# Expert results that are gated in the expert phase and added into the residual in DRAM, with the low weights made on VectorE

**Trace summary.** One profiled execution on the slowest core, in us unless ns is written; L12 is line 12 of the kernel. 1 busy time (PEld: TensorE's weight loads), 2 busy tenths in 40 slices (PEclk: granted clock), 3 DMA queues, 4 the chain that ended last, 5 costly groups with the idle time before them and its releaser, 6 DMA issues. The chain is left out here.

```text
span 1743.7 us, 29049 instructions
## 1 busy us (share of the span) xinstructions
PE 1389.5 (80%) x7752; PEld 1108.5 (64%) x7752; DVE 1058.7 (61%) x3083; ACT 767.6 (44%) x1148; POOL 918.9 (53%) x823
## 2 busy tenths in 40 slices
PE   3666488888559999999956888888489999999930
PEld 2334366776458888888843565656368888888830
DVE  5999667777534555554535688785445545545536
ACT  4565365555134443443325666664043443443300
POOL 4665226666645666666641246454545666565620
PEclk9788799999679999999987899896589999999975
DMA  4000001111144444444312112100244444444327
GB/s 133 1 0 0 6 9 36 36 35 35 67 152 127 138 141 126 133 144 131 124 40 59 39 49 72 56 31 32 86 152 128 131 143 126 127 145 130 110 72 226
DMA packets 117167, 153.71 MB, mean 88 GB/s; under 512 B 27014, under 2 KB 76188, under 8 KB 117106
## 3 DMA queue, kind: packets, MB, share of 16 engines
q1 hardware_dynamic: 98498, 117.99, 22.6%
q0 software_dynamic: 18176, 33.88, 5.6%
q10 hardware_dynamic: 432, 1.13, 0.2%
HBM read 110.11 MB, written 46.47 MB: 90 GB/s over the span
## 5 line engine op out<-in xcount | busy, mean ns | idle before, releaser
L952 POOL DMA_INDIRECT expert_results<-experts_y_tm,experts_places x312 | 305.0, 977 | 311.1 <-DVE experts_y_tm L1059 235.7
L1026 ACT ACTIVATE experts_gelu<-bank,experts_b_bg 128x512 f32<-128x512 f32 x312 | 214.4, 688 | 459.8 <-PE bank L974 455.9
L997 PEld LDWEIGHTS bank<-experts_w_down,experts_hidden 128*128 128x128 f32 x2496 | 290.4, 192 | 9.5 <-issue 2.7
L997 PE MATMUL bank<-experts_w_down,experts_hidden 128*128 128x128 f32 x2496 | 291.2, 275 | 1.9 <-issue 1.9
L1049 DVE SCALAR_TENSOR_TENSOR experts_hidden<-bank,experts_b_bg,experts_gelu 128x512 f32<-128x512 f32 x312 | 226.4, 745 | 102.1 <-ACT experts_gelu L1026 97.1
L972 PE MATMUL bank<-experts_x_high,experts_w_up_high 128*128 128x512 f32 x624 | 263.5, 422 | 23.4 <-DVE experts_hidden L1049 23.1
L973 PE MATMUL bank<-experts_x_low,experts_w_up_high 128*128 128x512 f32 x624 | 248.6, 398 | 0.0
L974 PE MATMUL bank<-experts_x_high,experts_w_up_low 128*128 128x512 f32 x624 | 248.3, 398 | 0.0
L945 POOL TENSOR_TENSOR experts_w_up_low<-experts_w_up,experts_w_up_high 128x1024 fp32r<-128x1024 f32 x78 | 185.4, 2377 | 35.3 <-ACT experts_w_up_high L1016 34.7
L1068 DVE TENSOR_TENSOR experts_places<-experts_to_second,experts_token_first 128x4 uint32<-128x4 f32 x78 | 59.4, 762 | 216.6 <-DMA expert_results<-experts_y_tm,experts_places 216.4
L659 POOL DMA_INDIRECT expert_rows_in<-cmix_r_normed,cmix_slot_lists x128 | 129.5, 1012 | 72.8 <-DVE cmix_slot_lists L761 36.5
(11 more groups left out here) (274 smaller groups left out, 2510.5 us busy)
## 6 DMA issues: line engine op xcount, KB each, us to landing
experts_w_up<-in_moe_up SPq DMA_DIRECT2D x78, 512.0 KB, 4.5
experts_w_down<-in_moe_down SPq DMA_DIRECT2D x78, 320.0 KB, 2.9
experts_x_tm<-expert_rows_in SPq DMA_DIRECT2D x78, 260.0 KB, 3.9
attn_y_rows<-expert_results SPq DMA_DIRECT2D x32, 256.0 KB
fin_y_rows<-expert_results SPq DMA_DIRECT2D x32, 256.0 KB, 3.1
expert_results<-experts_y_tm,experts_places POOLq DMA_INDIRECT x312, 3.4
expert_rows_in<-filler_rows SPq DMA_DIRECT2D x18, 260.0 KB, 2.6
residual<-in_x SPq DMA_DIRECT2D x16, 256.0 KB, 2.9
```

The source lines that it names most:

```text
L952: pool.indirect_dma_start(ys, bass.IndirectOffsetOnAxis(ap=ids[b][:, j:j + 1], axis=0), yt[b][:, j, :], None, bounds_check=2 * TOKENS - 1, ...
L997: last = pe.matmul(psY[b][:, j * P:(j + 1) * P], hd[b][:, c, j * P:(j + 1) * P], wd[b][:, c * P:(c + 1) * P], start=c == 0, stop=c == HID - 1)
L1026: act.activation(gl[c % 2][:], psG[c % 2][:], ACT.Gelu, bias=bu[b][:, HID + c:HID + c + 1]).then_inc(gelu_done, 1)
```

**Old kernel.**

| what | us or share |
|---|---|
| time, median of 3 runs | 1746.7 |
| span of the profiled execution | 1743.7 |
| TensorE matmul busy | 1389.5 (80%) |
| VectorE busy | 1058.7 (61%) |
| ScalarE busy | 767.6 (44%) |
| GpSimd busy | 918.9 (53%) |
| GpSimd, low weights (128x1024), 78 times | 185.4 busy, 2377 ns each |
| GpSimd, scatter of results, 312 DMAs | 305.0 busy, 977 ns each |
| VectorE before `places`, idle, released by the scatter's DMA | 216.4 |
| TensorE in 500 to 860 us (first expert phase) | 349.07 of 360 busy, granted clock 0.99 |
| TensorE in 1700 to 1744 us (last phase) | 0 busy, DMA share 0.77 |

**Computes.**

```python
x = x + attn_a(layernorm(x))            # time mix, channel mix
x = x + moe(layernorm(x))               # experts1
x = x + attn_b(layernorm(x))            # linear attention
x = x + moe(layernorm(x))               # experts2

def moe(x):
    probs = softmax(x @ router_w.T)
    token_probs, probs_idx = top_k(probs, 2)
    gates = sum(token_probs[..., None] * one_hot(probs_idx, 8), -2)
    for e in range(8):
        h = gelu(x @ wg[e].T + bg[e]) * (x @ w1[e].T + b1[e])      # 128 -> 512
        acc += (h @ w2[e].T + b2[e]) * gates[..., e]               # 512 -> 128
    return acc
```

**Change tried.** The residual is written to DRAM at the end of channel mix and of attention (`residual_rows`, and for the second time directly the output). A row of the table now carries the token number, the first expert and both gates; a filler row has a dump place behind the tokens and gates of zero. In the expert phase VectorE adds the bias, multiplies by the gate and hands the rows to an indirect DMA that adds them into the residual in DRAM. Since a token can occur in two experts but only once in one, GpSimd waits for the scatter of the tile before only where the expert changes; `tile_landed` holds the semaphore value to wait for, made in `plan`. The low weights are made by VectorE, as the last of its parts, in place of GpSimd. Attention loads the residual back, the gated additions there are gone, and so is the last phase.

```diff
+ROWW = P + 4
+R_TOKEN, R_FIRST, R_GATE = P, P + 1, P + 2
+RES_ROWS = TOKENS + ROWS
...
+def store_x(sp, m, res, x_updated, stored):
+
+    def part(i, b, h):
+        sp.wait_ge(x_updated, i + 1)
+        sp.dma_start(rows_of(res, i), tiles(m.X, i)).then_inc(stored, 16)
+    return part
...
+        dve.memset(self.change[:, 0, 0:1], 0.0)
+        link(dve.tensor_tensor(self.change[:, 0, 1:], trow[0:1, 2, 1:], trow[0:1, 2, 0:XTILES - 1], ALU.not_equal))
+        link(dve.scalar_tensor_tensor(self.change[:, 0, :], trow[0:1, 2, :], float(E), self.change[:, 0, :], ALU.is_ge, ALU.max))
+        link(dve.scalar_tensor_tensor(self.change[:, 1, :], self.change[:, 0, :], float(T4 * 16),
+                                      m.const[0:1, C_LANDED:C_LANDED + XTILES], ALU.mult, ALU.add))
+        dve.tensor_scalar(m.tile_landed[:], self.change[:, 1, :], float(T4 * 16), None, ALU.max)
...
     def fill_tails(self, sp):
 
+        sp.wait_ge(self.step, SEQS * self.STEPS + 1)
         rows = self.xs[DUMMY:DUMMY + ROWS, :].rearrange("(p r) d -> p (r d)", p=P)
         sp.dma_start(rows, self.m.filler[:].rearrange("p r d -> p (r d)")).then_inc(self.filled, 16)
-        sp.wait_ge(self.step, SEQS * self.STEPS + 1)
...
 def experts
         @block.gpsimd
         def _(pool):
-            def low(i, b, h):
-                pool.wait_ge(wh_ready, i + 1)
-                if past(i, 2):
-                    pool.wait_ge(up_done, (i - 1) * HID)
-                pool.tensor_tensor(wl[b][:], w[b][:], wh[b][:], ALU.subtract).then_inc(wl_ready, 1)
-
             def store(i, b, h):
                 pool.wait_ge(y_ready, i + 1)
-                pool.wait_ge(ids_ready, i * 2 + 2)
+
+                if past(i, 1):
+                    landed = pool.value_load(m.tile_landed[0:1, bass.ds(i, 1)], min_val=T4 * 16, max_val=(XTILES + 1) // 2 * T4 * 16)
+                    pool.wait_ge(y_out[1 - b], landed)
                 pool.sem_inc(m.carrier, 1)
                 for j in range(T4):
-                    pool.indirect_dma_start(ys, bass.IndirectOffsetOnAxis(ap=ids[b][:, j:j + 1], axis=0), yt[b][:, j, :], None,
-                                            bounds_check=2 * TOKENS - 1, oob_is_err=False).then_inc(y_out[b], 16)
-
-            pipelined(pool, XTILES, (1, low), (3, store))
+                    pool.indirect_dma_start(res, bass.IndirectOffsetOnAxis(ap=ids[b][:, j:j + 1], axis=0), yt[b][:, j, :], None,
+                                            compute_op=ALU.add).then_inc(y_out[b], 16)
+
+            pipelined(pool, XTILES, (3, store))
...
+            def w_low(i, b, h):
+                dve.wait_ge(wh_ready, i + 1)
+                if past(i, 2):
+                    dve.wait_ge(up_done, (i - 1) * HID)
+                dve.tensor_tensor(wl[b][:], w[b][:], wh[b][:], ALU.subtract).then_inc(wl_ready, 1)
...
             def bias(i, b, h):
                 dve.wait_ge(b_in[b], h * 32 + 32)
                 dve.wait_ge(down_done, i + 1)
+                b2 = wd[b][:, H:].unsqueeze(1).to_broadcast([P, T4, P])
+                dve.tensor_tensor(yb[:], psY[b][:].rearrange("p (j c) -> p j c", c=P), b2, ALU.add).then_inc(y_biased, 1)
+                dve.wait_ge(y_biased, i + 1)
                 if past(h, 1):
                     dve.wait_ge(y_out[b], h * (T4 * 16))
-                b2 = wd[b][:, H:].unsqueeze(1).to_broadcast([P, T4, P])
-                dve.tensor_tensor(yt[b][:], psY[b][:].rearrange("p (j c) -> p j c", c=P), b2, ALU.add).then_inc(y_ready, 1)
+                dve.tensor_copy(ids[b][:], pf[b][:])
+                dve.tensor_tensor(yt[b][:], yb[:], gt[b][:].unsqueeze(2).to_broadcast([P, T4, P]), ALU.mult).then_inc(y_ready, 1)
 
             def places(i, b, h):
 
-                dve.tensor_scalar(to[:], mt[b][:, :, 1], m.tile_first[:, i:i + 1] if isinstance(i, int) else m.tile_first[:, bass.ds(i, 1)],
-                                  float(TOKENS), ALU.not_equal, ALU.mult).then_inc(ids_ready, 1)
+                mine = m.tile_first[:, i:i + 1] if isinstance(i, int) else m.tile_first[:, bass.ds(i, 1)]
+                first = mt[b][:, :, R_FIRST - P]
+                for k, is_mine in enumerate((ALU.is_equal, ALU.not_equal)):
+                    last = dve.scalar_tensor_tensor(go[:, k, :], first, mine, mt[b][:, :, R_GATE - P + k], is_mine, ALU.mult)
+                last.then_inc(ids_ready, 1)
                 dve.wait_ge(ids_ready, i * 2 + 1)
-                if past(h, 1):
-                    dve.wait_ge(y_out[b], h * (T4 * 16))
-                dve.tensor_tensor(ids[b][:], to[:], mt[b][:, :, 0], ALU.add).then_inc(ids_ready, 1)
-
-            pipelined(dve, XTILES, (1, x_low), (2, places), (2, hidden((0, 1))), (3, bias), (2, hidden((2, 3))))
+                dve.tensor_tensor(gt[b][:], go[:, 0, :], go[:, 1, :], ALU.add)
+                dve.tensor_copy(pf[b][:], mt[b][:, :, R_TOKEN - P]).then_inc(ids_ready, 1)
+
+            pipelined(dve, XTILES, (1, x_low), (2, places), (2, hidden((0, 1))), (3, bias), (2, hidden((2, 3))), (1, w_low))
...
 def attention
-                      (7, route.normalize(dve)), (5, softplus), (2, add(dve)), (2, stats), (2, aggregate),
+                      (7, route.normalize(dve)), (5, softplus), (2, stats), (2, aggregate),
...
-            pipelined(sp, SEQS, (0, fetch(sp)))
+            def load(i, b, h):
+                if past(h, 1):
+                    sp.wait_ge(x_in[b], h * 16)
+                sp.dma_start(tiles(m.X, i), rows_of(res, i)).then_inc(x_in[b], 16)
+
+            pipelined(sp, SEQS, (0, load), (7, store_x(sp, m, out, x_updated, stored)))
             route.fill_tails(sp)
+            sp.wait_ge(stored, SEQS * 16)
...
-def finish(nc, m, ys, out):
...
-            channel_mix(nc, m, XP, xs)
-        experts(nc, m, xs, ys, moe_up, moe_b, moe_down, "experts1")
-        attention(nc, m, ys, xs)
-        experts(nc, m, xs, ys, moe_up, moe_b, moe_down, "experts2")
-        finish(nc, m, ys, out)
+            channel_mix(nc, m, XP, xs, res)
+        experts(nc, m, xs, res, moe_up, moe_b, moe_down, "experts1")
+        attention(nc, m, res, xs, out)
+        experts(nc, m, xs, out, moe_up, moe_b, moe_down, "experts2")
```

More of the change, by code:

```diff
@@ L51 @@
 C_TOKEN = C_BASE + E
-NCONST = C_TOKEN + TILES
+C_DUMP = C_TOKEN + TILES
+C_LANDED = C_DUMP + T4
+NCONST = C_LANDED + XTILES
 TOKENS = TILES * P
-ROWW = P + 2
-NOWHERE = 4.0 * TOKENS
+ROWW = P + 4
+R_TOKEN, R_FIRST, R_GATE = P, P + 1, P + 2
+RES_ROWS = TOKENS + ROWS
 def past(i, n):
@@ L103, in __init__ @@
         self.ones = sb("ones", [P, P])
-        self.gates = sb("gates", [P, TILES, 2])
         self.carry = sb("next_slot", [P, E])
@@ L109, in __init__ @@
         self.tail_row = sb("tail_row", [1, E], I32)
+        self.tile_landed = sb("tile_landed", [1, XTILES], I32)
         self.zeros = sb("zeros", [P, SEQ])
@@ L159, in _ @@
             pool.memset(m.filler[:, :, 0:P], 0.0)
-            pool.memset(m.filler[:, :, P:P + 1], NOWHERE)
-            pool.memset(m.filler[:, :, P + 1:], 0.0)
+            pool.memset(m.filler[:, :, P:], 0.0)
             pool.memset(m.half[:], -0.5)
@@ L404, in _, with channel_mix @@
             pipelined(pe, SEQS, (4, kvr), (5, project), (2, transpose))
-def channel_mix(nc, m, XP, xs):
+def channel_mix(nc, m, XP, xs, res):
     ctx, sb, sem = phase(nc, "cmix")
@@ L435, in channel_mix @@
         out_done, tanh_ready, gated, summed, x_updated = sem("out_done"), sem("tanh_ready"), sem("gated"), sem("summed"), sem("x_updated")
+        stored = sem("stored")
         route = Route(m, xs, sem, sb, x_updated, m.banks[6], m.banks[7])
@@ L550, in _ @@
         def _(sp):
+            pipelined(sp, SEQS, (3, store_x(sp, m, res, x_updated, stored)))
             route.fill_tails(sp)
+            sp.wait_ge(stored, SEQS * 16)
         @block.tensor
@@ L597, in tiles, with rows_of @@
     return t[:, bass.ds(i * T4, T4), :]
+def rows_of(t, i):
+    tv = t[0:TOKENS, :].rearrange("(s t p) d -> s p t d", p=P, t=T4)
+    return tv[i] if isinstance(i, int) else tv[bass.ds(i, 1)].rearrange("a p t d -> (a p) t d")
+def store_x(sp, m, res, x_updated, stored):
[3 more added lines that the diff above has]
+    return part
 class Route:
@@ L630, in __init__ @@
         self.trow = sb("tile_rows", [P, 3, XTILES])
+        self.change = sb("expert_changes", [1, 2, XTILES])
         self.psT = psT
@@ L719, in part @@
             done(dve.tensor_reduce(first[:, 0, :], eq[:], AX, ALU.min))
-            dve.tensor_copy(self.nt[b][:, :, P + 1], first[:, 0, :])
+            dve.tensor_copy(self.nt[b][:, :, R_FIRST], first[:, 0, :])
             tokens = m.const[:, C_TOKEN + i * T4:C_TOKEN + (i + 1) * T4] if isinstance(i, int) else m.const[:, bass.ds(i * T4 + C_TOKEN, T4)]
-            dve.tensor_copy(self.nt[b][:, :, P], tokens)
+            dve.tensor_copy(self.nt[b][:, :, R_TOKEN], tokens)
             done(dve.tensor_tensor(mask[:, 0], im8, over(first[:, 0, :]), ALU.is_equal))
@@ L751, in part @@
```

(43 more changed lines are left out.)

**Effect.** The kernel now needs 3.0% more time.

The changed kernel takes 1796.65 us (median of 4 runs, 1793.91 to 1799.36) beside 1746.84 us for the kernel before; the ratio is 1.0303, 95% interval 1.027 to 1.0335. It is slower by 50 us. The profiled execution has a span of 1792.9 us, 49.2 more than the 1743.7 of before.

What follows compares the result with a forecast made beforehand. TensorE was taken to set the pace in the two expert phases, where the change adds work. Sum: 1746.7 + 127 - 52 - 20 + 5 = 1807 us, 8 in 10 between 1772 and 1842; slower 0.88.

Steps and rivals of the forecast that it cites:

- The later start of the products: Expert phases: VectorE's low-weight subtraction, estimated 1.15 us, behind the last hidden chunk starts TensorE's next products 1.9 us later per tile.
- the way to the other side: Low weights in 0.6 us (+85), attention's whole 36 us, phase heads and ends 10 us shorter: about 1739 us; faster 0.09.
- The wait that goes: Expert phases: TensorE's 0.27 us wait per tile for a hidden chunk goes, as VectorE no longer stops for a scatter before.
- the net in the tile shown: Expert phases: later products less the removed wait give +1.65 us a tile, over 77 of the 78 tiles +127 us.
- The adding scatters beside TensorE's longer period: Expert phases: ordered scatters and their adding should fit beside TensorE's longer period, the waited scatter being one tile old.
- the rival that they land too late and stretch the tiles: Expert phases: adding scatters could land too late and stretch the tiles to some 1840 us; no chance of its own given.
- The last phase: End of the kernel: removing this phase, 3% of the chain that ended last, takes away 52 us.
- Attention: Attention phase: VectorE loses eight additions a sequence, 36 us for 16 sequences, of which 20 us counted as gain.
- Stores, filler rows and plan: The residual's stores, later filler rows and the longer plan cost some 5 us.

**Why the prediction was right on the outcome, and which of its terms were off.**

**Main cause.** The change slows the kernel because VectorE makes the next tile's low weights behind this tile's last hidden chunk. That chunk (the last of four in which VectorE makes a tile's hidden values) needs the last up products, so TensorE, which sets the pace, has only four short transposes to do until the hidden chunk and the 1.22 us subtraction are over. Its next products start 1.94 us later, 128.6 us of waits in all. Moving the subtraction ahead of the bias in VectorE's order, with nothing else touched, took the kernel from 1796.65 to 1642.75 us, 6% below the kernel before. Putting the late subtraction alone into the kernel before took that one from 1745.99 to 1852.33 us (one run), with the same 128.6 us of waits.

- **The later start of the products** (forecast: VectorE's subtraction of 1.15 us behind the last hidden chunk starts them 1.9 us later). It held: 1.94 us, with a subtraction of 1.22 us, so the faster subtraction of 0.6 us, the way to the other side, did not come. For its length the Trainium skill (VectorE: DVE Perf Modes, section on the TRN2 errata) gives (N + 151) / 0.96 ns for an fp32 add of two tensors, measured at N of 512 and 2048; for 1024 elements that makes an estimate of 1224 ns. The trace agrees with 1215 ns on the mean.
- **The wait that goes** (forecast: 0.27 us a tile, the idle time printed at the second half of the up products; it goes since VectorE no longer stops for a scatter ahead of its hidden chunks). Mis-sized: it was 0.51 us. The printed idle time counts from the modelled end of the down products; from start to start this stretch fell from 3.99 to 3.48 us. So the net in the tile shown is +1.42 us, not +1.65, and the steady tiles of both phases gave +104 us, not +127. This is the largest error of the sum. The reason given left out a part of the mechanism, told below this list.
- **The adding scatters beside TensorE's longer period** (forecast: they fit). They did in the steady tiles: with scatters that only write, TensorE's wait was the same 128.6 us and the kernel took 1785.72 us, 11 less, most of it at the ends of the two expert phases. So the rival that they land too late and stretch the tiles did not come. At those ends the last scatters, 1.86 us from start to start, and one landing stand alone; they cost 5.5 and 5.7 us more than before, the heads of the phases 1.3 and 1.9, and these 14 us were not in the sum.
- **The last phase** (forecast: -52 us from 3% of the chain). Measured from the start of the last scatter to the end: -56.6 us. The chain's shares are rounded to whole per cent.
- **Attention** (forecast: 20 of VectorE's 36 us of additions come back). Too much: the stretch between its first and last statistics shortened by 10.3 us in the profiled run, at a granted clock of 0.94, and by 5.5 us in the run with the low weights earlier, at the 0.91 of the kernel before. VectorE was busy for 26 us less in 240 us, but its wait for TensorE's logits rose from 6.8 to 28.6 us in 220 us, so most of what it saved turned into waiting for other engines.
- **Stores, filler rows and plan** (forecast: +5 us). Not visible as a cost: all between the last scatter of the first expert phase and the first product of the second fell by 13.4 us, and the time up to the first product of the first rose by 0.5 us.

In the kernel before, the hidden chunk that TensorE waited for was held up by two things in a row. The operation that makes a tile's places on VectorE started only when a scatter had landed, and it then lasted 0.64 us, until GpSimd's subtraction was over (716.18 beside 716.15):

```profile
713.77 2.38 POOL L945 TENSOR_TENSOR experts_w_up_low<-experts_w_up,experts_w_up_high 128x1024 fp32r<-128x1024 f32 x1
715.54 0.64 DVE L1068 TENSOR_TENSOR experts_places<-experts_to_second,experts_token_first 128x4 uint32<-128x4 f32 x1 [3.06 <-DMA expert_results<-experts_y_tm,experts_places]
716.10 1.40 DVE L1049 SCALAR_TENSOR_TENSOR experts_hidden<-bank,experts_b_bg,experts_gelu 128x512 f32<-128x512 f32 x2
```

With nothing but the subtraction moved to VectorE in the kernel before, VectorE still waited 302.9 us for scatters, but this operation took 163 ns on the mean in place of 762, and TensorE's wait for hidden chunks fell from 23.1 to 1.8 us. The prediction named the scatter alone. The longer tiles of that run also give the scatters more time, so the share of each cause stays open.

In sum the stages give +49.2 us where +60 were forecast. That the sum came so near is in part luck: the steady tiles gave 23 us less than forecast, and the heads and ends of the expert phases 14 us that it left out.

The changed kernel with the low weights back on GpSimd took 1792.46 us (one run), so leaving them there, with the rest of the change as it is, would not have helped: VectorE's cast of four numbers then lasts until GpSimd's subtraction ends. The Trainium skill (SBUF — State Buffer, section "Who interferes with whom") says that copies and casts on VectorE can run in a two-port mode, and that in this mode VectorE contends with GpSimd for a shared pair of SBUF ports, which the one that issues first keeps for its whole instruction. The trace agrees, with a cast of 2420 ns on the mean beside 170 ns where GpSimd makes no low weights. With the cast moved ahead of the hidden chunks the kernel took 1943.03 us (one run), as the cast then waited 377.9 us for scatters to land; the share of the cast in the 1792 us stays open.

**What to carry to other kernels.**

When work moves to another engine, its length matters less than its place in that engine's order: look for the operation just ahead of it, ask what releases that one, and whether the bounding engine waits for both. The same 1.22 us cost 1.94 us a tile behind the last hidden chunk and nothing in a stretch in which VectorE stood still. For what a removed wait gives back, take the distance from start to start of the bounding engine, not the printed idle time behind a modelled end.

**What the runs showed of the hardware.**

An adding scatter costs more than a writing one, in GpSimd's instruction and in the DMA queue. The software queue (packets, MB, share of 16 engines), first with adding and then with writing only:

```profile
q0 software_dynamic: 53120, 37.79, 14.8%
```

```profile
q0 software_dynamic: 18176, 37.79, 5.8%
```

The bytes that the queue counts are the same. The 34,944 packets more are 112 for each of the 312 scatters of 128 rows, and the queue's share of the engines is 2.6 times as high. GpSimd's instruction takes 1.57 instead of 1.02 us. With TensorE waiting for the low weights, none of it reached the time of a steady tile: the down products of the first expert phase span 439.9 us with adding and 439.8 without.

A short VectorE operation that started while GpSimd made low weights lasted until these were done. In the first expert phase of the changed kernel with the low weights back on GpSimd, 34 of the 39 casts started under a subtraction, and in the kernel before 35 of the 39 operations that make the places. Every one of them ended 0.02 to 0.05 us behind the subtraction.
